# Attention probabilities split into fp16 halves before TensorE transposes them

## The edit

A unit's probabilities are no longer scaled in place as float32. GpSimd writes the scaled tile as fp16 into `halves` (high), and VectorE writes scaled value minus high as the low half, 589 elements per row, from two SBUF operands; the row factor is made for two tiles at a time, in two dependent steps. TensorE transposes both halves as fp16, 40 transposes of 128 columns a unit instead of 20 of float32, eight to a PSUM bank of 2 x 512 fp16. One copy of 1024 fp16 elements per row takes a block out: blocks 0, 2 and 4 by ScalarE, 1 and 3 by VectorE. The block of 77 keys is no longer packed by DMA and takes three products instead of two.

The order moves too: scores, row minimum and exponential run two units ahead instead of one, and a unit's split one ahead; the scores of unit 1 and the split of unit 0 are done before the first turn. The experts' weights come in 8 loads through a buffer of two parts, and are split in the first 8 turns, 864 columns each. The steps of the first sequence's output and routing move to earlier turns, with routing on VectorE in turn 13.

```diff
-PEELED = 6
+PEELED = 8
...
-W_CHUNK = -(-W_ALL // (PAIRS * P)) * P
-W_PAD = PAIRS * W_CHUNK
+W_PART = W_ALL // (2 * PAIRS)
...
-        pt_hi, pt_lo = sb("pt_hi", [P, KT, SEQ], F16), sb("pt_lo", [P, KT, SEQ], F16)
-        ctx_lo = sb("ctx_lo", [CTX, SEQ], F16)
-        w_f = sb("w_f", [P, W_PAD])
-        w_hi, w_lo = sb("w_hi", [P, W_PAD], F16), sb("w_lo", [P, W_PAD], F16)
+        scaled = sb("scaled", [P, 2 * QT])
+        halves = sb("halves", [P, 2, QT, 2, KEYS], F16)
+        ident_h = sb("ident_h", [P, P], F16)
+        pt = sb("pt", [P, 2, 2, KT, SEQ], F16)
+        wo_bv = pt[:, 1, 0, 0:4, :].rearrange("p k q -> p (k q)").bitcast(F32).rearrange("p (h o) -> p h o", o=P)
+        w_f = sb("w_f", [P, 2, W_PART])
+        w_hi, w_lo = sb("w_hi", [P, W_ALL], F16), sb("w_lo", [P, W_ALL], F16)
...
+        def turn_bank(n):
+            return ps_t[n % 2][:, :].bitcast(F16).rearrange("k (a q) -> k a q", a=2)
...
-            sp.dma_start(w_f[:, 0:W_ALL], d["w_ffn"]).then_inc(ld_ffn, 16)
-            sp.wait_ge(prep_lo, PREP_JOBS + PREP)
-            for b in range(BATCH):
-                c = slice((b * KT + QT) * INNER, (b + 1) * KT * INNER)
-                sp.dma_start(v_hi[CTX:, c], v_hi[0:ROOM, c]).then_inc(ctx_packed, 16)
-                sp.dma_start(v_lo[CTX:CTX + REST, c], v_hi[ROOM:CTX, c]).then_inc(ctx_packed, 16)
-            with sp.Fori(0, UNITS) as u:
-                sp.wait_ge(pt_hi_done, u * KT + 1)
-                sp.dma_start(pt_lo[0:CTX, QT, :], pt_hi[0:CTX, QT, :]).then_inc(ctx_packed, 16)
-                sp.wait_ge(pt_lo_done, u * KT + 1)
-                sp.dma_start(pt_hi[CTX:, QT, :], ctx_lo[0:ROOM, :]).then_inc(ctx_packed, 16)
-                sp.dma_start(pt_lo[CTX:CTX + REST, QT, :], ctx_lo[ROOM:, :]).then_inc(ctx_packed, 16)
+            def weights(j, c):
+                sp.dma_start(w_f[:, c, :], d["w_ffn"][:, bass.ds(j * (2 * W_PART) + c * W_PART, W_PART)]).then_inc(ld_ffn[c], 16)
+            for c in range(2):
+                weights(0, c)
+            def refill(j, c):
+                sp.wait_ge(w_lo_done, j * 2 + c + 1)
+                weights(j + 1, c)
+            for n in range(2 * PAIRS - 2):
+                refill(n // 2, n % 2)
...
+            pool.wait_ge(consts, 1)
+            pool.tensor_copy(ident_h[:, :], ident[:, :]).then_inc(ident_h_ready, 1)
...
-            def normalise(t, p, u=None):
-                e = probs[:, p, t, :]
-                if u is None:
-                    pool.wait_ge(recip_ready, pool.snap(due, min_val=1, max_val=UNITS * QT))
-                    pool.reg_add(due, due, 1)
-                else:
-                    pool.wait_ge(recip_ready, u * QT + t + 1)
-                pool.tensor_scalar(e, e, recip[:, p * QT + t:p * QT + t + 1], S_P, ALU.mult,
-                                   ALU.mult).then_inc(probs_ready, 1)
-            def normalise_head(u, p):
-                for t in range(QT):
-                    normalise(t, p, u)
+            def high(u, t, p):
+                pool.wait_ge(scaled_ready, u * 2 + t // 2 + 1)
+                if u > 1:
+                    pool.wait_ge(turned, (u - 1) * KT)
+                pool.tensor_scalar(halves[:, p, t, 0, :], probs[:, p, t, :], scaled[:, p * QT + t:p * QT + t + 1], 1.0,
+                                   ALU.mult, ALU.mult).then_inc(hi_pool, 1)
...
-            def probs_high(u, s, p):
-                act.wait_ge(pt_ready, u * KT + s + 1)
-                k = ORDER[s]
+            def keep(u, k, p):
                 n = CTX if k == QT else P
-                act.activation(pt_hi[0:n, k, :], ps_t[(p * KT + s) % 2][0:n, :], ACT.Copy).then_inc(pt_hi_done, 1)
+                act.wait_ge(turned, u * KT + k + 1)
+                act.activation(pt[0:n, p, :, k, :], turn_bank(p * KT + k)[0:n, :, :], ACT.Copy).then_inc(kept_act, 1)
...
-            def turn(u, p, extra=None):
-                for t in range(QT):
-                    probs_high(u, t, p)
-                    exponentials(u + 1, t, 1 - p)
-                    if t == 0 and extra:
-                        extra(0)
-                probs_high(u, QT, p)
+            def turn(u, p, extra=None, ahead=True, behind=True):
+                if ahead:
+                    exponentials(u + 2, 0, p)
+                if behind:
+                    keep(u, 2, p)
+                if extra:
+                    extra(0)
+                if ahead:
+                    exponentials(u + 2, 1, p)
+                if behind:
+                    keep(u, 4, p)
+                if ahead:
+                    exponentials(u + 2, 2, p)
+                if behind:
+                    keep(u + 1, 0, 1 - p)
+                if ahead:
+                    exponentials(u + 2, 3, p)
...
-            def row_recip(u, t, p):
-                c = bass.ds(p * QT + t, 1)
-                dve.wait_ge(exp_done, u * QT + t + 1)
-                dve.reciprocal(recip[:, c], denom[:, c]).then_inc(recip_ready, 1)
-            def probs_low(u, s, p):
-                k = ORDER[s]
-                n = CTX if k == QT else P
-                dst = ctx_lo[:, :] if k == QT else pt_lo[:, k, :]
-                dve.wait_ge(pt_hi_done, u * KT + s + 1)
-                dve.tensor_tensor(dst, ps_t[(p * KT + s) % 2][0:n, :], pt_hi[0:n, k, :],
-                                  ALU.subtract).then_inc(pt_lo_done, 1)
+            def row_recip(u, half, p):
+                c = slice(p * QT + half * 2, p * QT + half * 2 + 2)
+                dve.wait_ge(exp_done, u * QT + half * 2 + 2)
+                dve.reciprocal(recip[:, c], denom[:, c]).then_inc(recip_done, 1)
+                dve.wait_ge(recip_done, u * 2 + half + 1)
+                dve.tensor_scalar(scaled[:, c], recip[:, c], S_P, None, ALU.mult).then_inc(scaled_ready, 1)
+            def low(u, t, p):
+                dve.wait_ge(hi_pool, u * QT + t + 1)
+                dve.scalar_tensor_tensor(halves[:, p, t, 1, :], probs[:, p, t, :], scaled[:, p * QT + t:p * QT + t + 1],
+                                         halves[:, p, t, 0, :], ALU.mult, ALU.subtract).then_inc(lo_done, 1)
+            def keep(u, k, p):
+                dve.wait_ge(turned, u * KT + k + 1)
+                dve.tensor_copy(pt[:, p, :, k, :], turn_bank(p * KT + k)[:, :, :]).then_inc(kept_dve, 1)
...
-            def turn(u, p, between):
+            def turn(u, p, between, ahead=True):
                 q = 1 - p
-                row_maximum(u + 1, 0, q, 0)
-                for k in range(KT):
-                    probs_low(u, k, p)
-                    if k < QT - 1:
-                        row_maximum(u + 1, k + 1, q, (k + 1) % 2)
-                    if k < QT:
-                        row_recip(u + 1, k, q)
-                    between(k)
+                def maximum(t):
+                    if ahead:
+                        row_maximum(u + 2, t, p, t % 2)
+                row_recip(u + 1, 0, q)
+                maximum(0)
+                low(u + 1, 0, q)
+                between(0)
+                maximum(1)
+                keep(u, 3, p)
+                low(u + 1, 1, q)
+                between(1)
+                row_recip(u + 1, 1, q)
+                low(u + 1, 2, q)
+                maximum(2)
+                between(2)
+                low(u + 1, 3, q)
+                maximum(3)
+                between(3)
+                keep(u + 1, 1, q)
...
+            row_recip(0, 0, 0)
+            row_recip(0, 1, 0)
+            for t in range(QT):
+                row_maximum(1, t, 1, t % 2)
+                low(0, t, 0)
+            keep(0, 1, 0)
...
-            turn(UNITS - 6, 0, after(lambda: residual(0)))
-            turn(UNITS - 5, 1, after(lambda: ffn_stats(0, 0)))
-            turn(UNITS - 4, 0, after(lambda: ffn_stats(0, 1)))
-            turn(UNITS - 3, 1, after(first_norm))
-            turn(UNITS - 2, 0, first_input)
+            def first_routing():
+                sorted_logits(0)
+                expert_columns(0)
+            turn(UNITS - 8, 0, after(lambda: residual(0)))
+            turn(UNITS - 7, 1, after(lambda: ffn_stats(0, 0)))
+            turn(UNITS - 6, 0, after(lambda: ffn_stats(0, 1)))
+            turn(UNITS - 5, 1, after(first_norm))
+            turn(UNITS - 4, 0, after(lambda: ffn_low(0)))
+            turn(UNITS - 3, 1, after(first_routing))
+            turn(UNITS - 2, 0, lambda s: None, ahead=False)
+            keep(UNITS - 1, 3, 1)
...
-            def transposes(u, s, p, free=False):
-                k = ORDER[s]
-                n = CTX if k == QT else P
-                if free:
-                    pe.wait_ge(pt_lo_done, u * KT + s - 1)
-                for t in range(QT):
-                    if s == 0:
-                        pe.wait_ge(probs_ready, u * QT + t + 1)
-                    last = pe.transpose(ps_t[(p * KT + s) % 2][0:n, t * P:(t + 1) * P],
-                                        probs[:, p, t, k * P:k * P + n], ident[:, :])
-                last.then_inc(pt_ready, 1)
```

(179 more changed lines are left out.)

12 lines of the change are left out of this document (removed).

## What the kernel has to compute

```python
def attention(x, latents):                       # context, normalised tokens
    xn, ln = layernorm(x), layernorm(latents)
    q = ln @ Wq + bq
    k, v = split(concat([xn, ln], axis=1) @ Wkv + bkv)
    q, k, v = heads(q) * DH ** -0.5, heads(k), heads(v)
    attn = softmax(einsum('bhid,bhjd->bhij', q, k), axis=-1)
    return merge(einsum('bhij,bhjd->bhid', attn, v)) @ Wo + bo

x = x + tanh(g_xattn) * attention(ctx, layernorm(x))
x = x + tanh(g_ffn) * experts(layernorm(x))      # 8 routed SwiGLU experts, top 2, and a shared one
```

## Baseline

| | us |
|---|---|
| median of 3 timed runs (lowest, highest) | 266.81 (266.58, 267.58) |
| span of the profiled execution | 265.1 |
| TensorE busy in it | 251.0 (95%) |
| VectorE | 221.4 (84%) |
| ScalarE | 179.9 (68%) |
| GpSimd | 105.1 (40%) |
| granted TensorE clock, mean | 0.991 |

### Profiler output for the unedited kernel

One profiled execution on the slowest core, in us unless ns is written; L12 is line 12 of the kernel. 1 busy time (PEld: TensorE's weight loads), 2 busy tenths in 40 slices (PEclk: granted clock), 3 DMA queues, 4 the chain that ended last, 5 costly groups with the idle time before them and its releaser, 6 DMA issues.

```text
span 265.1 us, 6012 instructions
## 1 busy us (share of the span) xinstructions
PE 251.0 (95%) x1798; PEld 152.6 (58%) x1798; DVE 221.4 (84%) x552; ACT 179.9 (68%) x354; POOL 105.1 (40%) x140
## 2 busy tenths in 40 slices
PE   7779999989999999999999999999999999999992
PEld 2736344556556665565666666656567565665662
DVE  1799999878888888888887888977598999788785
ACT  2469799767877777778776777676656565665651
POOL 3550022235333534353343427247673970313311
PEclk9799999999999999999999999999999999999999
DMA  6960000100000000000000000000000000100001
GB/s 226 438 280 2 1 1 0 58 16 24 26 24 8 15 24 24 12 12 24 24 19 9 24 28 23 7 20 24 0 4 0 2 0 0 42 0 0 0 0 40
DMA packets 7040, 9.82 MB, mean 37 GB/s; under 512 B 638, under 2 KB 6359, under 8 KB 6897
## 3 DMA queue, kind: packets, MB, share of 16 engines
q1 hardware_dynamic: 6826, 9.53, 10.4%
q10 hardware_dynamic: 199, 0.09, 0.1%
HBM read 6.26 MB, written 0.52 MB: 26 GB/s over the span
## 4 chain that ended last, share of the span: by engine, by line
PE 65%; DVE 18%; ACT 7%; issue 4%; DMA 2%; DVEq 1%; POOL 0%; SPq 0%; ACTq 0%
PE ps_t L978 13%; PE ps_s L871 8%; PE ps_s L873 8%; PE ps_s L872 8%; PE ps_o L871 6%; PE ps_o L873 6%; PE ps_o L872 6%; DVE xm L812 5%; ACT g_hi L518 4%; DVE v_lo L789 4%; DVE z L570 2%; PE ps_t L871 2%; PE ps_t L873 2%; PE ps_t L872 2%; DMA x_tok<-in_x 1%
## 5 line engine op out<-in xcount | busy, mean ns | idle before, releaser
L304 POOL TENSOR_SCALAR w_att<-w_att,recip 128x589 f32<-128x589 f32 x64 | 54.3, 848 | 103.8 <-DVE recip L655 103.8
L458 ACT ACTIVATE pt_hi<-ps_t 128x512 f16<-128x512 f32 (+1 forms) x80 | 47.1, 590 | 32.0 <-PE ps_t L978 31.3
L452 ACT ACTIVATE w_att<-w_att,shift 128x589 f32<-128x589 f32 (+1 forms) x64 | 49.9, 780 | 4.8 <-DVE w_att L649 4.7
L649 DVE TENSOR_SCALAR_CACHE_REDUCE w_att<-ps_s 128x589 f32<-128x589 f32 (+1 forms) x64 | 49.0, 766 | 4.9 <-PE ps_s L873 3.9
L662 DVE TENSOR_TENSOR pt_lo<-ps_t,pt_hi 128x512 f16<-128x512 f32 x64 | 43.7, 684 | 8.6 <-ACT pt_hi L458 8.6
L978 PE MATMUL ps_t<-ident,w_att 128*128 128x128 f32 (+1 forms) x320 | 48.9, 278 | 0.8 <-issue 0.6
L978 PEld LDWEIGHTS ps_t<-ident,w_att 128*128 128x128 f32 (+1 forms) x320 | 36.9, 143 | 9.6 <-issue 1.1
L871 PE MATMUL ps_s<-kv_hi,g_hi 128*128 (+2 forms) x128 | 37.0, 290 | 0.0
L872 PE MATMUL ps_s<-kv_lo,g_hi 128*128 (+2 forms) x128 | 36.9, 289 | 0.0
L513 ACT ACTIVATE v_hi<-ps_s 128x512 f32<-128x512 f32 x36 | 21.5, 597 | 20.4 <-PE ps_s L873 20.2
L873 PE MATMUL ps_s<-kv_hi,g_lo 128*128 (+2 forms) x128 | 31.1, 289 | 0.0
(11 more groups left out here) (168 smaller groups left out, 472.7 us busy)
## 6 DMA issues: line engine op xcount, KB each, us to landing
w_f<-in_w_ffn SPq DMA_DIRECT2D x1, 3456.0 KB, 15.3
pt_lo<-pt_hi SPq DMA_DIRECT2D x16, 77.0 KB
pt_hi<-ctx_lo SPq DMA_DIRECT2D x16, 51.0 KB
x_tok<-in_x SPq DMA_DIRECT2D x2, 256.0 KB, 5.1
w_att<-in_wk_t SPq DMA_DIRECT2D x1, 512.0 KB, 4.9
w_att<-in_wq_t SPq DMA_DIRECT2D x1, 512.0 KB, 6.0
w_att<-in_wv_t SPq DMA_DIRECT2D x1, 512.0 KB, 7.1
wo<-in_L_xattn_Wo SPq DMA_DIRECT2D x1, 512.0 KB, 7.6
```

Source lines behind the costliest of these rows:

```text
L304: pool.tensor_scalar(e, e, recip[:, p * QT + t:p * QT + t + 1], S_P, ALU.mult, ALU.mult).then_inc(probs_ready, 1)
L452: act.activation(e, e, ACT.Exp, scale=-1.0, bias=shift[:, c], accum_out=denom[:, c]).then_inc(exp_done, 1)
L458: act.activation(pt_hi[0:n, k, :], ps_t[(p * KT + s) % 2][0:n, :], ACT.Copy).then_inc(pt_hi_done, 1)
L649: dve.tensor_scalar(w_att[:, bass.ds((p * QT + t) * KEYS, KEYS)], ps_s[bank][:, 0:KEYS], -EXP_SCALE, None, ALU.mult, ALU.min, accum_out=sh ...
```

## Measured

Run time went up by 16.5%.

The kernel became slower: 311.58 us (310.49 to 312.17) against 267.19 us of the kernel before in the same runs, a ratio of 1.165 (95% interval 1.161 to 1.170). The forecast was 279 us, 270 to 291.

A forecast was written before the change was run, and what follows sets the result against it. VectorE's queue, with waits for GpSimd, was to bound the attention turns: 9.0 us over eight turns, 1.5 over six, fill 3, routing 1, less 2 at the end, sum +12.5; 279 us predicted, between 270 and 291.

The forecast's parts named there:

- TensorE's own work is even: TensorE, attention turns: twenty float32 transposes about 2.2 us, forty fp16 about 2.2, extra product 0.2; near 8.5 us a turn.
- VectorE becomes the bound: VectorE, attention turns: own work 7.5 us, with GpSimd waits 8.8, with weight columns 9.7 in eight turns, against 8.57.
- the copies cost it little: VectorE, each attention turn: two fp16 copies, each estimated at the 0.69 us of a 512-element subtraction.
- The slow copies: VectorE's fp16 copies at one element's pace, about 1.25 us each: 1.1 us a turn more, kernel above 290 us.
- its 0.9 for 864 weight columns: VectorE, eight attention turns: splitting 864 weight columns adds about 0.9 us, making the turn 9.7.
- the low half at 0.77 us whatever GpSimd does: VectorE, each attention turn: four low halves about 0.77 us each, like row minima of the same 589 elements.
- the wait for a whole GpSimd pass: VectorE, third low half behind its row factor: 0.88 us GpSimd pass in VectorE's order; with other tiles some 1.3.
- 8 x 9.7 + 6 x 8.8 + 1: Fourteen attention turns: 9.7 us in eight with weight columns, 8.8 in the other six, 1 for routing in a full turn.
- its rise of 11.5 us: Attention turns against 8.57 us each: 9.0 us over eight turns, 1.5 over the other six, 1 for routing.
- 3 us for the fill: Ahead of the first turn: four row minima and four low halves, TensorE mostly waiting, add about 3 us.
- 2 us back at the end: Last attention turns: being lighter, they give back 2 us.

## Review

### Why the prediction was wrong

The main cause of the slower kernel is VectorE's queue, as forecast, but it costs more than the sum had, because GpSimd stops VectorE. In the kernel after, a turn (the attention's work on one unit; sixteen in all) takes 10.68 us in the eight that also split weights, where TensorE needs 8.58. With only the place of one pair of row factors moved, the turn was 9.04 us and the kernel took 287.4 us instead of 311.6: 24 of the 44 us lost are waits for GpSimd and holds by it, not work. A hold is a stretch in which the profile records no wait and the instruction is only longer.

**Right: TensorE's own work is even.** The forecast was that twenty float32 transposes against forty of fp16, and one more product, leave TensorE near 8.5 us a turn. With the low halves cut to one column, and all transposes, copies and products kept, the turn was 8.58 us and TensorE was busy for 60.00 of 60 us. In the kernel after, sixteen fp16 transposes took 0.90 us, 0.056 each.

**Right: VectorE becomes the bound, and the copies cost it little.** A copy of 1024 fp16 elements out of PSUM took 0.68 us, as estimated, the time of a float32 operation on 512. The Trainium skill, "VectorE: DVE Perf Modes", section "Why PSUM operands drop a tier", allows an instruction with an operand in PSUM at most twice the plain rate, and only the plain rate for float32; 0.68 us for twice the elements agrees. The slow copies that the upper end of the forecast feared did not come. VectorE's own work in a turn that also splits weights was 8.60 us, where the forecast had 8.4; its 0.9 for 864 weight columns, for which it had no row, came out at 0.97.

**Wrong: the low half at 0.77 us whatever GpSimd does.** This is the step that failed: the time was taken from a row minimum of the same length, and the holds by GpSimd were put at nothing. The row minimum reads one operand from PSUM; the low half reads two from SBUF. Alone it takes 0.82 us, but 1.31 us when GpSimd is in a pass over SBUF, and in nearly every turn two of four met one: 0.98 us a turn, some 12.6 us in the first fourteen of the sixteen turns. With GpSimd's passes cut to one column the mean of the same instruction fell from 1076 to 828 ns. The kernel before had shown this, in timelines of GpSimd and VectorE that the forecast did not use:

```profile
106.99 0.76 POOL L304 TENSOR_SCALAR w_att<-w_att,recip 128x589 f32<-128x589 f32 x1 [1.26 <-DVE recip L655]
108.15 1.33 POOL L304 TENSOR_SCALAR w_att<-w_att,recip 128x589 f32<-128x589 f32 x1 [0.41 <-DVE recip L655]
...
160.05 0.76 POOL L304 TENSOR_SCALAR w_att<-w_att,recip 128x589 f32<-128x589 f32 x1 [0.41 <-DVE recip L655]
```

```profile
107.96 0.89 DVE L669 SCALAR_TENSOR_TENSOR w_lo<-w_f,w_hi  x1
```

The pass that started during VectorE's one instruction with two operands in SBUF took 1.33 us instead of 0.76. So it was in each of the ten turns that split weights; in the later turns, which have no such instruction, the pass at the same place took 0.76 (160.05). There GpSimd was held, and had time; the mean of 881 ns hid both values. The Trainium skill, "SBUF — State Buffer", section "Who interferes with whom", says that VectorE and GpSimd share one pair of SBUF ports, that a VectorE instruction with two SBUF inputs contends with a GpSimd instruction that reads SBUF, and that the order of issue decides who is stopped. The ports are not to be seen in a trace, but the runs agree on the contention and on the order: VectorE's instruction was there first when GpSimd's pass went from 0.76 to 1.33 us, and GpSimd's pass was there first (by some 0.06 us) when the low half went from 0.82 to 1.31. With the factors made early the low halves of the steady turns took 0.82 again, while GpSimd's four passes stretched from 3.0 to 3.56 us.

**Right in kind: the wait for a whole GpSimd pass.** The forecast had 1.3 us of waits a turn, 0.88 of them behind the second factors. The records show 0.89 there and 0.21 ahead of the first low half, 1.10 together.

So the turn with weights to split was 10.68 us instead of 9.7: 8.60 of work, 1.10 of waits, 0.98 of holds. Three of those without weights were 10.3 to 10.4 instead of 8.8: they too have the holds, and beside them the steps of the first sequence's output, some 0.6 to 1.1 us each, of which the forecast had counted only the routing. One turn took 13.35 us, because GpSimd made six small operations for the layer norm, 175.12 to 178.35 us, ahead of the next high half, and VectorE waited 2.58 us for it. Fourteen turns together took 153.3 us; the forecast's terms make 131.4 (8 x 9.7 + 6 x 8.8 + 1), and those of before took 122.6. The forecast had put those of before at 8.57 each, 120.0 us, from a single one of the shorter kind, so its rise of 11.5 us should have been 8.8. Of the 21.9 us between 131.4 and 153.3 the holds are 12.6. With the factors moved the fourteen turns took 130.2 us; that this is near 131.4 is chance, as the forecast's figure has 18 us of waits in it that this order doesn't have.

**Wrong: 3 us for the fill and 2 us back at the end.** VectorE's first turn began at 58.0 us instead of 47.6. Of these 10.4 us about 1.5 stand already ahead of the first row minimum, where kernels with the same preparation spread from 30.8 to 33.1 us. The other 9 are four row minima, four low halves, a wait of TensorE of 2.77 us and the first turned blocks' copies, in a row ahead of the loop: VectorE's records of them run from 49.12 to 57.98. At the end, the last two units had fewer products but took 4.3 us more, not 2 less: ScalarE's gate functions stood behind the last copy and a table load of 1.28 us, TensorE waited 3.75 us for them, and then ran at the lower clock, 0.63 us for a product of 0.38. With that order changed alone the kernel took 305.0 us, 6.6 less, and the last two units took 2.5 us less than before: the 2 us back were there, and the order hid them.

The profiled kernel rose by 45.3 us, where the forecast had 12.5. Of the 32.8 us between them 19.1 are in these fourteen turns, 7.4 in the fill and what lies ahead of it, and 6.3 at the end.

The falling clock is a consequence here. In the attention it dropped behind stops of TensorE, most of them in turns that VectorE set anyway, where it cost next to nothing: a turn with a mean granted clock of 0.87 took the same 10.68 us as those at 1.00, and two at 0.92 took 0.1 more. On the path it counted at the end. With the factors made early and the gate functions ahead of the last copies, both together, the kernel took 280.4 us, 1.050 of before (1.046 to 1.055). In its profile 8.2 of the 12.6 us that are left lie ahead of the first product of values, and 4.4 in the attention. The 8.2 are the fill, since the first row minimum started 0.75 us earlier than before. The 4.4 are 8.4 more in the turns and about 4 less in the last two units; of the 8.4 some 2 come from plain turns of 9.04 us, in which a hold of 0.43 on the second factor is left, and most of the rest from the first turn and those with the layer norm and routing. No run took these three apart.

### What to carry to other kernels

When a change gives VectorE an instruction with two operands in SBUF, don't take its time from one that reads PSUM alone: look in the trace for GpSimd instructions whose single times split into two values (0.76 and 1.33 here), and ask who will be stopped in the new order, the engine with time to spare or the one that sets the end. A mean over a group hides it.

When a step needs a small factor, a pass by another engine, and then comes back (factor, high half, low half), put the factor one long instruction or more ahead of its use: moving one line gave back 24 us of 44. And where a queue crosses from one phase to the next, what the next phase's first product waits for belongs ahead of the last phase's copies; that gave 6.6 us.

### What the runs showed of the hardware

- A hold strikes even the shortest instruction: a low half of one element took 0.21 us, and 0.70 during a GpSimd pass; a VectorE instruction that scales two elements took 0.60 instead of 0.17. The hold adds the same 0.49 us to one element and to 589.
- With passes and low halves interleaved GpSimd can be the one that yields: four passes of 0.76 us took 3.56 us instead of 2.98, and VectorE's low halves stayed at 0.82.
- An fp16 transpose of 128 columns took 0.056 us of TensorE, a float32 one 0.11 (0.44 for four): two fp16 halves cost TensorE the same as one float32 block.
- ScalarE needed 1.01 us for the copy of 1024 fp16 elements for which VectorE needed 0.68.
- GpSimd's clearing of the 9424 fp16 columns of the halves took 7.95 us and, during the preparation, put the first row minimum 7 to 8 us back.
